# A graph network's scatter loop: ends of odd regions copied out by ScalarE, one-hots ahead of the lower parts, Wg Wm from chunk 27 on

**Profile.** One profiled execution on the slowest core, in us unless ns is written; L12 is line 12 of the kernel. 1 busy time (PEld: TensorE's weight loads), 2 busy tenths in 40 slices (PEclk: granted clock), 3 DMA queues, 4 the chain that ended last, 5 costly groups with the idle time before them and its releaser, 6 DMA issues.

```text
span 361.0 us, 5012 instructions
## 1 busy us (share of the span) xinstructions
PE 327.1 (91%) x1976; PEld 266.1 (74%) x1976; DVE 191.9 (53%) x358; ACT 105.8 (29%) x183; POOL 49.4 (14%) x54
## 2 busy tenths in 40 slices
PE   2777998788949989999999999999999999999993
PEld 1555777466737878888888888888888888888882
DVE  6994676963142446103655326767690354323655
ACT  2151336242342344101344201313550355220000
POOL 2000000000010059601000001122184000000111
PEclk9998999999987999999999999999999999999998
DMA  6121003060000000000015000000700000000212
GB/s 228 27 63 58 0 7 114 3 232 4 0 3 0 0 2 0 2 0 0 2 36 196 2 0 0 3 0 2 249 17 0 0 2 0 0 4 3 87 61 87
DMA packets 8592, 13.45 MB, mean 37 GB/s; under 512 B 1906, under 2 KB 2290, under 8 KB 8564
## 3 DMA queue, kind: packets, MB, share of 16 engines
q1 hardware_dynamic: 8564, 13.05, 10.7%
HBM read 10.95 MB, written 2.10 MB: 36 GB/s over the span
## 4 chain that ended last, share of the span: by engine, by line
PE 82%; DVE 12%; issue 3%; ACT 1%; DMA 1%; DVEq 0%; POOLq 0%; POOL 0%; SPq 0%; ACTq 0%
PE psum L568 71%; PE psum L613 5%; DVE hot L912 2%; PE psum L554 2%; PE psum L601 2%; DVE wm_low L984 1%; DVE hot L909 1%; DVE wgt_low L971 1%; DVE sel L907 1%; PE psum L731 1%; DVE adj L966 1%; DMA src_i<-in_src 1%; PE psum L654 1%; PE psum L765 0%; ACT adj L403 0%
## 5 line engine op out<-in xcount | busy, mean ns | idle before, releaser
L613 PEld LDWEIGHTS psum<-hot,sel 128*128 128x128 bf16 x512 | 30.9, 103 | 17.0 <-issue 12.6
L613 PE MATMUL psum<-hot,sel 128*128 128x96 bf16 x512 | 35.6, 218 | 6.2 <-DVE hot L912 3.1
L389 POOL TENSOR_TENSOR small<-small 128x1 f32<-128x1 f32 x16 | 11.9, 742 | 162.4 <-DVE small L1135 162.4
L568 PE MATMUL psum<-at_high,x_high 128*128 128x512 f32 x64 | 26.5, 415 | 1.7 <-DVE x_low L1063 1.7
L568 PE MATMUL psum<-at_high,x_low 128*128 128x512 f32 x64 | 25.6, 401 | 0.0
L568 PE MATMUL psum<-at_low,x_high 128*128 128x512 f32 x64 | 25.6, 400 | 0.0
L971 DVE SCALAR_TENSOR_TENSOR g_low<-psum,g_high 128x512 fp32r<-128x512 f32 x16 | 10.2, 682 | 27.9 <-ACT g_high L403 27.9
L568 PE MATMUL psum<-y_high,at_high 128*128 128x512 f32 x64 | 25.0, 391 | 0.0
L568 PE MATMUL psum<-cnt,x_high 128*128 128x512 f32 x64 | 25.0, 390 | 0.0
L568 PE MATMUL psum<-y_low,at_high 128*128 128x512 f32 x64 | 24.9, 389 | 0.0
L568 PE MATMUL psum<-cnt,x_low 128*128 128x512 f32 x64 | 24.9, 389 | 0.0
(11 more groups left out here) (170 smaller groups left out, 746.6 us busy)
## 6 DMA issues: line engine op xcount, KB each, us to landing
wg_raw<-in_L_gnn_W_gcn SPq DMA_DIRECT2D x2, 1024.0 KB, 5.6
wm_raw<-in_L_gnn_W_mlp SPq DMA_DIRECT2D x2, 1024.0 KB, 6.7
x_raw<-in_x SPq DMA_DIRECT2D x1, 2048.0 KB, 9.1
xs<-in_x SPq DMA_DIRECT2D x1, 2048.0 KB, 9.1
w_raw<-in_L_gnn_W SPq DMA_DIRECT2D x2, 1024.0 KB, 6.9
out<-xs SPq DMA_DIRECT2D x8, 256.0 KB, 2.0
bias_bc<-in_L_gnn_b SPq DMA_DIRECT2D x1, 256.0 KB, 7.4
dst_i<-in_dst SPq DMA_DIRECT2D x1, 64.0 KB, 1.8
```

The source lines that it names most:

```text
L389: pool.tensor_tensor(r[:, 1:2], r[:, 0:1], power[:, 0:1], ALU.pow).then_inc(rstd_ready, 1)
L568: ins = pe.matmul(dest, s, m, start=first and n == 0, stop=end and n == len(pairs) - 1, skip_group_check=True)
L613: ins = pe.matmul(window(c, 1 if k == 0 else 0), stationary, moving, start=False, stop=False, skip_group_check=True)
```

**Old kernel.**

| what | value |
|---|---|
| median of three runs | 363.71 us (363.58 to 365.18) |
| the profiled execution's time | 362.79 us |
| its span | 361.0 us |
| granted TensorE clock, mean | 0.982 |
| TensorE matmul busy | 327.1 us (91%) |
| VectorE busy | 191.9 us (53%) |
| ScalarE busy | 105.8 us (29%) |
| GpSimd busy | 49.4 us (14%) |
| HBM read, written | 10.95 MB, 2.10 MB |

**Computes.**

```python
x = _layernorm(x + _L0_gnn_ref(x, edge_weight, W_gcn, b_gcn, W_mlp, b_mlp, edge_index))
x = _layernorm(x + _L1_gnn_ref(x, edge_index, W1, b1, W2, b2))
# x: 1024 x 512; 16384 edges, sorted by dst; all float32
def _L0_gnn_ref(...):
    A = zeros(N, N).at[src, dst].add(edge_weights)
    deg = sum(A, axis=1)
    dinv = where(deg > 0, deg ** -0.5, 0)
    A_norm = dinv[:, None] * A * dinv[None, :]
    for l in range(2):
        h = A_norm @ h
        h = h @ W_gcn[l] + b_gcn[l]
        h = leaky_relu(h @ W_mlp[l] + b_mlp[l], 0.01)
    return h
def _L1_gnn_ref(...):   # two GCN layers over the same edges with self-loops: a sum over
    ...                 # neighbours scaled by the in-degree, a product with W, a bias, a ReLU between
```

**Change tried.** Even regions are copied out whole, odd ones without the two ends that they share with their neighbours; ScalarE copies those ends apart, and VectorE adds them in six groups. A clear writes only the two ends of each block. The degree products of the first 35 chunks are done together after chunk 34. Fillers hang on chunks instead of regions, with Wg Wm in halves; offsets are loaded in 14 pieces into two sets of registers. The second Wm has a buffer of its own. Batches 0, 1 and 2 share a buffer. After the loop TensorE waits for the groups of ends that a block of adjacency needs.

```diff
+    AHEAD = 5
+    LATE_END = NR - 1 - AHEAD
+    BOUNDARIES = [(1, 4), (5, 8), (9, 12), (13, 14), (15, 16), (17, 19)]
...
-        fillers = {0: [("wgt0", 0), ("wgt0", 1)], 1: [("wgt0", 2), ("wgt0", 3)], 2: [("wc0", 0)], 3: [("wc0", 1)],
-                   4: [("wc0", 2)], 5: [("wc0", 3)], 6: [("bias0", 0)], 7: [("biasb0", 0), ("wgt1", 0)],
-                   8: [("wgt1", 1), ("wgt1", 2)], 9: [("wgt1", 3)], 10: [("bias1", 0)], 11: [("biasb1", 0)],
-                   12: [("wc1", 0)], 14: [("wc1", 1)], 16: [("wc1", 2)], 17: [("wc1", 3)]}
+        fillers = {3: [("wgt0", 0, 1)], 7: [("wgt0", 1, 1), ("wgt0", 2, 1)],
+                   15: [("wgt0", 3, 1)], 27: [("wc0", 0, 0), ("wc0", 0, 1)], 31: [("wc0", 1, 0), ("wc0", 1, 1)],
+                   34: [("wc0", 2, 0)], 40: [("wc0", 2, 1), ("wc0", 3, 0)], 47: [("wc0", 3, 1), ("bias0", 0, 1)], 53: [("biasb0", 0, 1), ("wgt1", 0, 1)],
+                   60: [("wgt1", 1, 1), ("wgt1", 2, 1)], 66: [("wgt1", 3, 1)], 73: [("bias1", 0, 1)],
+                   79: [("biasb1", 0, 1), ("wc1", 0, 0)], 86: [("wc1", 0, 1)], 92: [("wc1", 1, 0)],
+                   99: [("wc1", 1, 1)], 105: [("wc1", 2, 0)], 112: [("wc1", 2, 1)],
+                   CH - 1: [("wc1", 3, 0), ("wc1", 3, 1)]}
...
+        loads = [0, 16, 28, 35, 41, 48, 61, 74, 80, 87, 93, 100, 106, 113]
...
+        def buffer_of(n):
+            return max(0, n - 2) % 3
...
+        def copies(r):
+            return sum(4 if q % 2 else 2 for q in range(r + 1))
+
+        def ends_at(kind, b0, b1):
+            if b0 > LATE_END:
+                return late_ends[:, kind, :, b0 - LATE_END - 1:b1 - LATE_END, :]
+            return bass.AP(tensor=(cnt if kind else adj), offset=REGION * (b0 + AHEAD) + WINDOW,
+                           ap=[[NB * N, P], [N, NB], [REGION, b1 + 1 - b0], [1, WINDOW]])
...
             def evacuate(r):
...
-                if r:
-                    act.wait_ge(head_added, 2 * r)
-                else:
-                    act.wait_ge(region_done, 1)
+                act.wait_ge(region_done, r + 1)
...
+                for n, (b0, b1) in enumerate(BOUNDARIES):
+                    if b0 + AHEAD == r:
+                        act.wait_ge(head_added, 2 * (n + 1))
+                lead = WINDOW if r % 2 else 0
                 copy(adj[:, :, d0 + lead:d1], slot[:, 0, :, lead:d1 - d0]).then_inc(evacuated, 1)
                 copy(cnt[:, :, d0 + lead:d1], slot[:, 1, :, lead:d1 - d0]).then_inc(evacuated, 1)
+                if r % 2:
+                    last = min(r + 1, NR - 1)
+                    for kind in range(2):
+                        ends = bass.AP(tensor=psum, offset=(2 * (r % 2) + kind) * BANK,
+                                       ap=[[8 * BANK, P], [PITCH, NB], [REGION, last + 1 - r], [1, WINDOW]])
+                        copy(ends_at(kind, r, last), ends).then_inc(evacuated, 1)
...
             def clear(r):
                 if r >= 2:
-                    pe.wait_ge(evacuated, 2 * (r - 1))
+                    pe.wait_ge(evacuated, copies(r - 2))
...
+                    if r in (0, 1, NR - 1):
+                        pe.matmul(slot, none[:], zeros, start=True, stop=False, skip_group_check=True)
+                    else:
+                        ends = bass.AP(tensor=psum, offset=(2 * (r % 2) + kind) * BANK,
+                                       ap=[[8 * BANK, P], [PITCH, NB], [PITCH - WINDOW, 2], [1, WINDOW]])
+                        pe.matmul(ends, none[:], zeros[:, 0:2 * COLS].rearrange("p (h a d) -> p h a d", h=NB, a=2),
+                                  start=True, stop=False, skip_group_check=True)
...
+            LATE_HW = 35
             for c in range(CH):
...
+                if c >= LATE_HW:
+                    ins = degree(c)
...
+                if c == LATE_HW - 1:
+                    pe.wait_ge(flag_ready, 1)
                     pe.wait_ge(hw_made, 1)
-                    for k in range(first_batch):
+                    for k in range(LATE_HW):
                         ins = degree(k)
...
+                for name, i, part in fillers.get(c, []):
+                    filler(name, i, part)
+                if c + 1 in loads:
+                    load_offsets(c + 1)
...
+                pe.wait_ge(adj_ready, 1)
             with pe.Else():
                 pe.nop()
-            pe.wait_ge(adj_ready, 1)
...
             def turn_adjacency(name, h, j):
-                if name == "at" and j == 0:
-                    pe.wait_ge(head_added, 2 * (NR - 1))
                 if name == "at":
-                    pe.wait_ge(evacuated, 2 * min(NR, -(-P * (j + 1) // REGION)))
+                    last = min(NR - 1, (P * (j + 1) - 1) // REGION)
+                    pe.wait_ge(head_added, 2 * (1 + min(n for n, (_, b1) in enumerate(BOUNDARIES) if b1 >= last)))
...
-            check_windows()
-            dve.wait_ge(spill_ready, 1)
-            make_hw()
-            for n in (1, 2):
-                for k in range(5):
-                    make(n, k)
-                if n == 1:
-                    take_flag()
-            later = [(n, k) for n in range(3, NBATCH) for k in range(5)]
...
+            def add_ends(n):
+                b0, b1 = BOUNDARIES[n]
+                dve.wait_ge(evacuated, copies(b1))
...
+            make_all(1)
+            make_all(2)
+            for i in range(3):
+                lower_fill("wgt0", i)
+            make_all(3)
+            lower_wm(0)
+            lower_fill("wgt0", 3)
+            check_windows()
+            make_all(4)
+            lower_fill("wc0", 0)
+            dve.wait_ge(spill_ready, 1)
+            make_hw()
+            take_flag()
+            lower_fill("wc0", 1)
+            make_all(5)
+            lower_fill("wc0", 2)
+            add_ends(0)
+            lower_fill("wc0", 3)
+            make_all(6)
+            lower_fill("wgt1", 0)
+            lower_wm(1)
+            add_ends(1)
+            make(7, 0)
+            lower_fill("wgt1", 1)
+            lower_fill("wgt1", 2)
+            for k in range(1, 5):
+                make(7, k)
+            lower_fill("wgt1", 3)
+            make_all(8)
+            add_ends(2)
+            lower_fill("wc1", 0)
+            make_all(9)
+            lower_fill("wc1", 1)
...
+            add_ends(3)
+            add_ends(4)
+            lower_fill("wc1", 2)
...
-            lower_at("at", 0, 0)
             dve.wait_ge(pow_ready, 1)
             dve.tensor_tensor(dinv, dinv, deg_pos, ALU.mult).then_inc(dinv_ready, 1)
-            lower_at("at", 0, 1)
+            lower_fill("wc1", 3)
+            lower_at("at", 0, 0)
```

More of the change, by code:

```diff
@@ L127, in gnn_resnorm @@
         h3_low = at("h3_low", B1, [P, KD, N], F32R)
+        again(B2, 16 * KB)
+        late_ends = at("late_ends", B2, [P, 2, NB, NR - 1 - LATE_END, WINDOW], F32)
         again(B2)
@@ L151, in gnn_resnorm @@
         wg_raw = at("wg_raw", WB, [P, KD, D], F32)
+        wm_next = at("wm_next", WB, [P, KD, D], F32)
         again(WB)
@@ L163, in gnn_resnorm @@
         ones3 = at("ones3", SM, [3, P], F32)
-        cursor[SM] -= 4 * P
+        base_row = at("base_row", SM, [1, P], F32)
+        step_row = at("step_row", SM, [1, P], F32)
+        cursor[SM] -= 12 * P
         bias_bc = at("bias_bc", SM, [P, D], F32)
@@ L216, in gnn_resnorm @@
         ring = []
-        fillers = {0: [("wgt0", 0), ("wgt0", 1)], 1: [("wgt0", 2), ("wgt0", 3)], 2: [("wc0", 0)], 3: [("wc0", 1)],
[3 rows of a table removed]
-        filling = [t for r in range(NR) for t in fillers.get(r, [])]
-        ring += [("prep", 0, 5), ("prep", 1, 6), ("prep", 2, 7), ("prep", 3, 4), ("prep", 4, 7), ("deg", 0, 4)]
+        fillers = {3: [("wgt0", 0, 1)], 7: [("wgt0", 1, 1), ("wgt0", 2, 1)],
[5 rows of a table added]
+                   CH - 1: [("wc1", 3, 0), ("wc1", 3, 1)]}
+        stops = sorted(set(closing) | set(fillers))
+        filling = [(name, i) for c in sorted(fillers) for name, i, part in fillers[c] if part]
+        loads = [0, 16, 28, 35, 41, 48, 61, 74, 80, 87, 93, 100, 106, 113]
+        assert all(c - 1 in fillers for c in loads[1:])
+        loads = dict(zip(loads, loads[1:] + [CH]))
+        ring += [("prep", 0, 5), ("prep", 1, 6), ("prep", 2, 7), ("prep", 3, 4), ("prep", 4, 4), ("deg", 0, 4)]
         n_fill = [0]
@@ L375, in _ @@
             pool.wait_ge(adj_ready, 1)
-            pool.wait_ge(evacuated, 2 * NR)
+            pool.wait_ge(evacuated, copies(NR - 1))
             pool.wait_ge(x_low_made, NB)
@@ L417, in split_wm @@
                 for k in range(KD):
-                    copy(wm_high[:, k, :], wm_raw[:, k, :]).then_inc(wm_high_ready, 1)
+                    copy(wm_high[:, k, :], (wm_next if l else wm_raw)[:, k, :]).then_inc(wm_high_ready, 1)
             def evacuate(r):
                 d0 = REGION * r
-                lead = WINDOW if r else 0
-                d1 = min(d0 + PITCH, N)
                 slot = psum[:, 2 * (r % 2):2 * (r % 2) + 2, :].rearrange("p k (h d) -> p k h d", d=PITCH)
-                if r:
```

(141 more changed lines are left out.)

18 lines of the change are left out of this document (10 added, 8 removed).

**Predicted.** VectorE was taken to bound the start, TensorE the loop (last chunk near 88 us), then the end: adjacency products near 92.5 instead of 108.51, 16 us gained plus perhaps half a microsecond of clock; 347.5 us, range 341 to 354.

**Outcome.** The edit saved 4.2% of the run time.

The median of four runs fell from 363.94 (363.58 to 365.18) to 348.45 us (347.88 to 350.00), 15.5 us less; the ratio is 0.9575 with a 95% interval of 0.9535 to 0.9615. The profiled execution took 348.03 us with a span of 346.2 us, 14.8 us shorter than the span before, at a mean granted clock of 0.991 instead of 0.982.

A forecast was written before the change was run, and what follows sets the result against it.

The forecast's parts named there:

- the start: Up to chunk 34, VectorE as limit: first Wg Wm block at about 23 us instead of 29.60, chunk 34 ending near 36.
- the clock: At the end of the stretch, where TensorE's clock was 0.77 from 100 us on: perhaps half a microsecond gained.
- the loop: From chunk 34 to the last chunk, TensorE as limit: 45 us of work plus 7 of waits, ending near 88.
- the end: Behind the last chunk: adjacency products begin about 4.5 us later, near 92.5 instead of 108.51, as work fills the degree-power wait.
- VectorE's additions: At the copy-outs of the loop: additions of region ends no longer hold each copy-out; no separate size given.
- The clears: In the loop: a clear pair falls from 0.44 to about 0.16 us, 192 of 512 columns being left; 2.5 us.
- 7 us of waits: In the loop behind chunk 34: waits for copy-outs and offset loads should still cost 7 us.
- The work that the sum put at 45 us: TensorE behind chunk 34: 93 chunks (21 us), five Wg Wm blocks (14), transposes and bias products (about 7), 15 clears (2.5).
- The rival: In the loop: grouped additions and lower parts wait for late chunks, TensorE idles, its clock halves; 367 us, chance of slower 0.03.

**Why the time came out as predicted, and which steps of the sum did not.**

- **The time.** 347.5 us was predicted, in a range of 341 to 354; 348.45 was measured, at a ratio of 0.9575 (0.9535 to 0.9615). The direction and the place were right: of the 14.8 us between the two profiled spans, 12.9 are gained before the adjacency products begin, 108.51 us into the span before and 95.64 after, and 1.9 behind that point. That the total came within 1 us is partly luck: the start ended 1.3 us earlier than predicted and the clock gave 1.4 us more, while the loop took 3.2 us longer and the end 1.3.

- **The main cause** is that TensorE no longer stands behind VectorE's work in two places: at the start, where the order of work was changed, and at the copy-outs, which no longer wait for VectorE's additions. With both put back the kernel took 358.98 us, so they are 10.5 of the 15.5 us. With the start alone put back (degree table, flag and window check early, Wg Wm on chunks 21, 27, 34 and 40, VectorE's old order of the first batches) it took 354.47, 6.0 us more; with the additions alone put back, 356.24, 7.8 more. They overlap by 3.3 us, so which of the two is larger is not shown: on top of the start the additions are 4.5 us, on top of the additions the start is 2.7. At the start the additions delayed the first Wg Wm block by 3.2 us, at a place in VectorE's order that I chose. The clears and the place of the last Wg Wm block together came to 2.1 us on top of the start (356.59), which is not clear of the scatter (355.11 to 359.91).

- **The start: right in size, only in part in its reason.** The prediction moved chunk 34 from 41.43 to about 36 us, the degree products included; the next block began at 34.67. It named VectorE as the limit there, with the degree table, the window check and the lower parts in front of the one-hots. The table and the check alone are not it: put back in front, with the degree products run along their chunks, they cost 1.1 us (349.57), although the first Wg Wm block moved from 24.62 to 29.23. Much of the rest is that TensorE had nothing to do while the lower parts were made. With the start put back it stood idle for 2.75 us in front of the block that hung on chunk 21, with six chunks whose one-hots were ready behind it, and then ran that block in 4.58 us instead of 2.84 at a lower granted clock. Hung on chunk 27, those chunks fill the wait. The chunks of the blocks and VectorE's order of the lower parts were only put back together, so what each is worth alone is not shown.

- **VectorE's additions: a term that the sum did not have.** The prediction said that they "no longer hold each copy-out" and gave that no price of its own, only 7 us of waits that would remain. It was 7.8 us when undone alone, and 4.5 us on top of the undone start. In that last pair the waits for copy-outs are 2.4 against 0.7 us, the clock between 70 and 80 us was 0.83 instead of 1.00, which is up to 1.7 us, and 0.8 us more pass behind the last chunk.

- **The clears: the term of 2.5 us does not show in the time, but is not shown to be empty.** With clears of 512 columns again the kernel took 349.23 us, at a ratio of 0.9576 against 0.9575. A clear did get shorter, 251 ns in the mean for 192 columns against 412 for 512 in the kernel before. Of the longer clears, 1.4 us went into waits for offsets and the flag that became shorter. Most of the rest can have been covered by the clock: from the first Wg Wm block to the first adjacency product both kernels took 71.0 us, but the changed kernel was granted 0.83 between 80 and 90 us, up to 1.7 us lost, and the one with long clears 1.00. The Trainium skill, "PSUM — Partial Sum Buffer", section "The four PSUM rules", states that the first matmul of a group clears status bits for the whole zero region, not data, whatever elements it writes; by it 192 columns clear as much as 512. The shorter time of one such clear agrees with a cost that follows the columns written, and no run here looks at the bits themselves.

- **The loop: 88 us predicted for the last chunk, 89.9 measured.** From the block behind chunk 34 it took 55.2 us instead of 52. Of the 7 us put down for waits, 6.1 are in the trace behind 34 us: 5.2 on issue, 0.9 on copy-outs. The size was right, but the share was not foreseen: the loads of 13 and 15 offsets alone made 2.58 and 2.31 us of them, and after the second TensorE ran chunks at a granted clock of 0.57 from 84 to 88 us, which the sum did not have: up to 1.7 us. The work that the sum put at 45 us was then some 47 (an estimate: 55.2 less 6.1 and 1.7); where that lies is not shown. With the loads spread over long fillers the kernel took 345.76, 2.7 us less.

- **The end: right, a little too short.** 4.5 us were predicted from the last chunk to the first adjacency product; it was 5.8 (89.85 to 95.64). Of the 1.3 us, 0.7 are the last Wg Wm block's lower part, which stands in front of the first transposed block's in VectorE's order. That the block fills a wait agrees with the trace: back in the loop, TensorE waited 1.8 us for VectorE's branch in its place and the first adjacency product came 2.1 us later, in part by a lower clock. By the medians that cost 2.0 us (350.44), which is not clear of the scatter.

- **The clock: half a microsecond predicted, 1.9 measured.** Before, TensorE ran the first adjacency products, 108 to 112 us, at a granted clock of 0.50, after an idle stretch; after, it was granted 1.00 there. The first product came 3.1 us later than the 92.5 predicted, and the clock gave 1.4 of that back.

- **The rival.** That grouped additions and lower parts in VectorE's fixed order would starve TensorE did not happen in the changed kernel: behind chunk 34 no wait for one-hots is in its trace. It shows once the loads are out of the way, with 1.09 us in front of chunk 80.

What stays open: with start and additions put back, 4.7 us remain to the kernel before. Of the 4.0 us between the two profiled spans (357.0 and 361.0), 1.9 lie behind the first adjacency product, where of these two only the kernel before ran at half clock. The clears and the last block may account for some of the rest. The buffer of its own for the second Wm (before, TensorE waited 1.3 us for its lower part) and the Wg Wm blocks in halves were not undone alone.

**What to carry to other kernels.**

When a fixed program order makes a fast engine wait, look first at what stands ready behind the instruction that waits, and hang the late work on a later point; here the order of the whole start was worth 6.0 us, and moving the degree table alone about 1. Undo parts of a change one at a time and also on top of each other, since single costs overlap: 6.0 and 7.8 us alone were 10.5 together. A part that the arithmetic prices well (the clears) may not show in the time, because waits and the granted clock take it up; look at both before calling it worthless.

**What the runs showed of the hardware that was not expected.**

Loads of registers on TensorE's queue, which the page of the profile counts nowhere as busy, are dear. From the start of the filler in front of them to the next chunk, 13 offsets took 3.65 us (50.92 to 54.57), 15 took 3.95 (80.24 to 84.19) and 7 took 1.96 and 1.74 (69.54 to 71.50, 76.54 to 78.28), 0.25 to 0.28 us for each. Counted so, they run while the filler's matmuls do, and what the filler does not cover is idle time that the profile calls issue.

The half clock turned up in other places in nearly every kernel, mostly after idle stretches or waits of TensorE. In the changed kernel it followed the wait of 2.31 us and not the one of 2.58 us:

```profile
54.57 0.41 PE L672 MATMUL psum<-hot,sel 128*128 128x96 bf16 x4 [2.58 <-issue]
54.82 0.18 PE L678 MATMUL psum<-hw,sel 128*128 128x24 bf16 x1
...
84.19 0.58 PE L672 MATMUL psum<-hot,sel 128*128 128x96 bf16 x4 [2.31 <-issue]
84.56 0.23 PE L678 MATMUL psum<-hw,sel 128*128 128x24 bf16 x1
...
84.00:88.00 4.00, 3.70 (x47) 3.55 (x47) 0.00 (x0) 1.08 (x4) 0.00 (x0) 0.57 0.00 0
```

So a removed wait can bring more or less than its own length, by a microsecond or two, and small differences between such kernels are partly that.
